# Attention output gets PSUM tiles of its own, and the row-maximum bias is transposed by a DMA

## What was changed

The 65 output columns go to two tiles of their own (`p_av`). Pass B waits for the second exponential of two heads before (`exp_done`), and no longer for the copy of the output; the output pass waits for the copy of the output of two heads before (`av_free`). The negated bound is written into a 128x128 bf16 tile whose other columns are zero, a DMA transposes all of it in SBUF, and 16 rows of the result go to DRAM as before.

```diff
--- before.py
+++ after.py
@@ -516,8 +516,10 @@
     s_rd = sb("s_rd", [128, 1], F32, st2)
     s_avs = [sb("s_avs0", [128, 65], F32, st2), sb("s_avs1", [128, 65], F32, st2)]
     p_A = [ps("p_A0", [128, 256], F32, st2), ps("p_A1", [128, 256], F32, st2)]
-    p_trb = ps("p_trb", [16, 128], BF16, st2)
     p_B = [ps("p_B0", [128, NJ * 128], F32, st2), ps("p_B1", [128, NJ * 128], F32, st2)]
+    p_av = [ps("p_av0", [128, 65], F32, st2), ps("p_av1", [128, 65], F32, st2)]
+    s_nbp = sb("s_nbp", [128, 128], BF16, st2)
+    s_nbTp = sb("s_nbTp", [128, 128], BF16, st2)
 
     bstride = 1 - J[0]
     st_p2 = {
@@ -531,7 +533,8 @@
         "nb4": [0, 0],
         "gd_store": [0, 0],
         "pA_guard": 0,
-        "trb_guard": 0,
+        "av_free": [0, 0],
+        "exp_done": [0, 0],
     }
 
     def p2_tile_loads(qt):
@@ -576,16 +579,13 @@
 
     def p2_passA_tail(qt):
         bi = qt & 1
-        V(lambda v, bi=bi: v.tensor_scalar_mul(s_nb[bi][:, :], s_b[bi][:, :], -1.0))
+        V(lambda v, bi=bi: v.tensor_scalar_mul(s_nbp[:, 0:16], s_b[bi][:, :], -1.0),
+          waits=[(qNB[bi ^ 1], qNB[bi ^ 1].n)])
         nb_ms = vC.n
-        T(lambda t, bi=bi: t.transpose(p_trb[:, :], s_nb[bi][:, :], s_id[:, :]),
-          incs=[(tM, 1)], waits=[(vC, nb_ms), (vC, st_p2["trb_guard"])])
-        trb_ms = tM.n
-        V(lambda v, bi=bi: v.tensor_copy(s_nbT[bi][:, :], p_trb[:, :]), waits=[(tM, trb_ms)])
-        nbT_ms = vC.n
-        st_p2["trb_guard"] = nbT_ms
-        DA(qNB[bi], lambda s, bi=bi: s.dma_start(d_nb.ap()[bi], s_nbT[bi][:, :]),
-           waits=[(vC, nbT_ms)])
+        DA(qNB[bi], lambda s: s.dma_start(s_nbTp[:, :], s_nbp[:, :], transpose=True),
+           waits=[(vC, nb_ms)])
+        DA(qNB[bi], lambda s, bi=bi: s.dma_start(d_nb.ap()[bi], s_nbTp[0:16, :]),
+           waits=[(qNB[bi], qNB[bi].n)])
         DA(qNB[bi], lambda s, bi=bi: s.dma_start(
             bass.AP(s_nb4[bi], 0, [[64 * H * 128, 2], [128, H], [1, 128]]),
             bass.AP(d_nb, bi * H * 128, [[0, 2], [128, H], [1, 128]])),
@@ -598,7 +598,7 @@
         g, r0 = h // 2, (h % 2) * 64
         pB = p_B[par]
         q3 = s_qt[bi][:, :].rearrange("p (c t) -> p c t", c=8)
-        fw = [(vC, st_p2["pB_free"][par]), (qNB[bi], st_p2["nb4"][bi])] +              ([(qMT, mt_q), (qQT[bi], st_p2["qld"][bi])] if h == 0 else [])
+        fw = [(sC, st_p2["exp_done"][par]), (qNB[bi], st_p2["nb4"][bi])] +              ([(qMT, mt_q), (qQT[bi], st_p2["qld"][bi])] if h == 0 else [])
         for bk in range(NJ // 4):
             T(lambda t, h=h, bk=bk, pB=pB, r0=r0, bi=bi: t.matmul(
                 pB[:, bk * 512:(bk + 1) * 512].rearrange("p (r q) -> p r q", r=4),
@@ -625,6 +625,8 @@
                waits=[(tM, st_p2["pb_ms"][h])] +
                      ([(vC, st_p2["mask_done"][par])] if hx == 0 else []))
             e_ms = sC.n
+            if hx == 1:
+                st_p2["exp_done"][par] = e_ms
             V(lambda v, h=h, par=par, hx=hx, HW2=HW2: v.tensor_tensor(
                 s_at[par][:, hx * HW2:(hx + 1) * HW2],
                 s_E[par][:, hx * HW2:(hx + 1) * HW2],
@@ -637,17 +639,17 @@
     def p2_av(qt, h):
         bi = qt & 1
         par = h & 1
-        pB = p_B[par]
         (at1, at2) = st_p2["at_ms"][h]
+        pav = p_av[par]
         for jj in range(NJ):
             ktile = HT + qt + J[jj]
             fw = ()
             if jj == 0:
-                fw = [(vC, at1)]
+                fw = [(vC, at1), (vC, st_p2["av_free"][par])]
             elif jj == NJ // 2:
                 fw = [(vC, at2)]
-            T(lambda t, jj=jj, ktile=ktile, h=h, pB=pB, par=par: t.matmul(
-                pB[:, 0:65],
+            T(lambda t, jj=jj, ktile=ktile, h=h, pav=pav: t.matmul(
+                pav[:, 0:65],
                 s_at[par][:, jj * 128:(jj + 1) * 128],
                 V4[:, ktile, h, :],
                 start=(jj == 0), stop=(jj == NJ - 1)),
@@ -655,15 +657,16 @@
               waits=fw)
         av_ms = tM.n
         st_p2["av_done_t"][par] = av_ms
-        V(lambda v, pB=pB, par=par: v.tensor_copy(s_avs[par][:, :], pB[:, 0:65]),
+        V(lambda v, pav=pav, par=par: v.tensor_copy(s_avs[par][:, :], pav[:, 0:65]),
           waits=[(tM, av_ms)])
-        st_p2["pB_free"][par] = vC.n
+        st_p2["av_free"][par] = vC.n
         V(lambda v, par=par: v.reciprocal(s_rd[:, :], s_avs[par][:, 64:65]),
           waits=([(qGT[bi], st_p2["gld"][bi]), (qGD[bi], st_p2["gd_store"][bi])] if h == 0 else []))
         V(lambda v, h=h, bi=bi, par=par: v.scalar_tensor_tensor(
             s_gd[bi][:, h * 64:(h + 1) * 64], s_avs[par][:, 0:64], s_rd[:, :],
             s_gtt[bi][:, h * 64:(h + 1) * 64], ALU.mult, ALU.mult))
 
+    V(lambda v: v.memset(s_nbp[:, :], 0.0))
     p2_tile_loads(0)
     for grp in range(4):
         p2_passA_grp(0, grp)
```

## The program it belongs to

```python
q, k, v = jnp.split(xn @ w_qkv, 3, axis=-1)            # 16 heads of 64
src = jnp.clip(t_idx[:, None] - offsets[None, :], 0, None)   # offsets 0..32, 48, ..., 1536
scores = jnp.einsum('bhnd,bhnod->bhno', q, k[:, :, src, :]) * scale + pos_bias
scores = jnp.where(invalid[None, None], -jnp.inf, scores)
out = jnp.einsum('bhno,bhnod->bhnd', jax.nn.softmax(scores, axis=-1), v[:, :, src, :])
x = x + out * sigmoid(xn @ w_gate + b_gate) @ w_out
```

## Baseline

| | us |
|---|---|
| median of 2 timed runs (5822.08 and 6163.24) | 5992.66 |
| the profiled execution's own time | 5666.02 |
| its span, slowest core | 5664.2 |
| PE busy | 4114.7 |
| DVE busy | 1072.6 |
| ACT busy | 617.4 |

### Its profile

One profiled execution on the slowest core, in us unless ns is written; L12 is line 12 of the kernel. 1 busy time (PEld: TensorE's weight loads), 2 busy tenths in 40 slices (PEclk: granted clock), 3 DMA queues, 4 the chain that ended last, 5 costly groups with the idle time before them and its releaser, 6 DMA issues.

```text
span 5664.2 us, 53744 instructions; the slowest of 8 cores (5636.7 to 5664.2 us)
## 1 busy us (share of the span) xinstructions
PE 4114.7 (73%) x20242; PEld 1880.9 (33%) x20242; DVE 1072.6 (19%) x2276; ACT 617.4 (11%) x802; POOL 194.0 (3%) x159
## 2 busy tenths in 40 slices
PE   0111668355555555557779889999999889999999
PEld 0000323122222222223334334444444334444444
DVE  0344323233333333340121020000001020000001
ACT  0000000022222222101100200000000200000000
POOL 0000000000000000000000010000000110000000
PEclk9655889555555555568889999999999999999999
DMA  3332131200000000222222575665557565555557
GB/s 53 73 80 59 23 72 33 38 12 12 7 12 12 12 12 8 62 75 41 41 49 98 88 92 66 79 79 78 77 75 135 88 90 75 75 75 75 75 75 141
DMA packets 493791, 342.58 MB, mean 60 GB/s; under 512 B 64563, under 2 KB 455732, under 8 KB 491492
## 3 DMA queue, kind: packets, MB, share of 16 engines
q0 software_dynamic: 384176, 219.69, 29.2%
q1 hardware_dynamic: 109364, 119.46, 7.4%
HBM read 513.56 MB, written 53.61 MB: 100 GB/s over the span
## 4 chain that ended last, share of the span: by engine, by line
PE 67%; DMA 10%; DVE 9%; ACT 6%; issue 4%; SPq 2%; DVEq 1%; ACTq 0%; POOLq 0%
PE p L947 42%; ACT s_E L623 5%; PE p_B L603 4%; PE p_B L612 4%; PE p_f L850 3%; PE p_f L831 3%; PE p_f L881 3%; PE p_gm L398 2%; DMA s_xb<-xT 2%; DVE s_at L628 2%; PE p_gm L460 2%; PE p_o L761 1%; DVE s_avs L658 1%; DVE s_b L570 1%; DMA s_w<-wqkv 1%
## 5 line engine op out<-in xcount | busy, mean ns | idle before, releaser
L947 PE MATMUL p<-s_hb,s_hs 128*128 128x512 bf16 x6144 | 1336.7, 380 | 48.8 <-DMA s_hs<-w1T 21.5
L947 PE MATMUL p<-s_ha,s_hs 128*128 128x512 bf16 x5120 | 1110.2, 380 | 35.6 <-DMA s_hs<-h1T 32.9
L947 PEld LDWEIGHTS p<-s_hb,s_hs 128*128 128x128 bf16 x6144 | 600.2, 98 | 785.4 <-issue 73.4
L947 PEld LDWEIGHTS p<-s_ha,s_hs 128*128 128x128 bf16 x5120 | 501.7, 98 | 644.0 <-issue 43.5
L603 PE MATMUL p_B<-s_nb,s_onesb 1*128 1x512 bf16 x512 | 258.0, 604 | 492.3 <-DVE s_rd L661 247.5
L623 ACT ACTIVATE s_E<-p_B 128x512 bf16<-128x512 f32 x512 | 305.8, 597 | 934.8 <-PE p_B L612 888.3
L1005 DVE SCALAR_TENSOR_TENSOR s_oo<-p,s_s,s_rr 128x1024 f32<-128x1024 f32 x16 | 20.5, 1284 | 1993.8 <-PE p L947 1902.7
L628 DVE TENSOR_TENSOR s_at<-s_E,s_MT 128x512 bf16<-128x512 bf16 x512 | 217.9, 426 | 670.6 <-ACT s_E L623 667.5
L308 PE MATMUL p_s<-s_xb,s_onescb 128*1 128x512 bf16 x56 | 24.2, 612 | 401.0 <-DMA s_xb<-xT 401.0
L612 PEld LDWEIGHTS p_B<-s_qt,s_K 64*128 64x128 bf16 x2048 | 196.2, 137 | 213.5 <-issue 213.5
L612 PE MATMUL p_B<-s_qt,s_K 64*128 64x128 bf16 x2048 | 263.9, 307 | 0.0
(11 more groups left out here) (100 smaller groups left out, 1951.7 us busy)
## 6 DMA issues: line engine op xcount, KB each, us to landing
s_hs<-h1T POOLq DMA_DIRECT2D x32, 2048.0 KB, 15.9
s_hs<-h2T POOLq DMA_DIRECT2D x32, 2048.0 KB, 16.0
s_hs<-w1T POOLq DMA_DIRECT2D x32, 512.0 KB, 5.9
s_hs<-w2T POOLq DMA_DIRECT2D x32, 512.0 KB, 5.8
s_hs<-w3T POOLq DMA_DIRECT2D x8, 2048.0 KB, 19.1
s_x<-xT SPq DMA_DIRECT2D x7, 2048.0 KB, 16.0
d_grep<-d_gtab SPq DMA_DIRECT2D x16, 512.0 KB, 28.2
d_r<-s_r SPq DMA_DIRECT2D x4, 2048.0 KB, 7.0
```

What stands on the lines that cost most here:

```text
L947: T(lambda t, o2=o2, kc=kc, b=b, pp=pp, src3=src3, sl3=sl3, n_kc=n_kc: t.matmul(pp[:, b * 512:(b + 1) * 512], sl3[:, kc, o2 * 128:(o2 + 1) ...
```

## A guess before measuring

The prediction took a closed ring through DVE's 65-column copy in the attention stage to bind, no engine being full: 5666 - 486 + 15 + 5 = 5200 us profiled-like, likeliest timed 5360 us, range 5110 to 5600.

## On the chip

New time over old: 0.9115, so faster.

The changed kernel takes 5172.73 us (median of 12 runs, 5147.11 to 5396.12) against 5749.3 us (median of 10, 5664.22 to 6163.24) before. The ratio is 0.9115, 95% interval 0.9069 to 0.9161: faster by 8.9%. The profiled execution took 5167.66 us, against 5666.02.

A forecast was written before the change was run, and what follows sets the result against it.

The forecast's parts named there:

- the copy's wait was a closed ring: Attention stage: bias and score matmuls wait for DVE's 65-column copy behind the present head's mask products; removing it saves 486.0 us.
- the DMA transpose shows only before the first tile: Attention stage: the DMA transpose hides in ten heads, 26 us, except before the first tile, about 5 us.
- the strongest way to a slower kernel: Attention stage: DMA transpose takes 75 us, a tile about 95 us instead of 78, time near 6270 us; slower 0.02.
- the PE transpose only that it goes: Attention stage: the PE transpose goes and a DMA transpose takes its place; no saving given.
- The forecast for an execution like the profiled one: Whole kernel: 5666 us less 486 for the waits, plus 15 for DVE and 5 for the DMA transpose, 5200 us.
- VectorE stands close behind TensorE and costs 15 us: Attention stage: DVE needs about 2.8 us a head, PE about 2.6, nearly level; 15 us taken back.
- the clock would not repay anything: Attention stage, granted clock 0.50: nothing granted for a rise of the clock.
- VectorE would swallow most of a rise: Attention stage: DVE, nearly level with PE, would mostly swallow a rise of the clock; nothing granted.
- The predicted time: Whole kernel: likeliest timed result 5360 us, range 5110 to 5600; faster by over 2% at chance 0.95.
- 160 us were added: Whole kernel: likeliest timed result 5360 us against 5200 profiled-like, as earlier timed runs lay 156 and 497 us above.

## Looking back

### Why the prediction was right, and where its numbers were off

Main cause. The matmuls that open a head waited for VectorE's copy of 65 output columns out of the score tile of two heads before, and that copy stood on VectorE behind the mask products of the present head, which need the exponentials of the present head. That closed a ring: the matmuls of one head could not start under the exponentials and products of the head before. A turn took 4.65 us, of which TensorE idled 2.12. With the columns in PSUM tiles of their own the wait is gone, the turn takes 2.48 us, and the attention stage 728.5 us instead of 1244.7. With that one wait put back and all else of the change kept, the kernel took 5702.67 us, 1.0043 of before: the wait is the gain.

- That the copy's wait was a closed ring on the path to the end, worth 245.4 + 240.6 = 486.0 us of TensorE's waiting: right. Both waits are gone. With the 40.4 us of the PE transpose (below), less 13.1 us of new waits for VectorE and 2.2 us for query loads, that is 511.1 of the 516.2 us by which the stage got shorter. Core 2's span fell by 509.7 us, and later stages only moved forward.
- That the DMA transpose shows only before the first tile, about 5 us: right, it was 3.2. The first bias matmuls waited 7.3 us for their rows instead of 4.1. From the issue of the DMA transpose to that of the store behind it 2.29 us pass (1434.88 to 1437.17), in rows of after:

```profile
1434.63 0.17 DVE L582 TENSOR_SCALAR s_nbp<-s_b 128x16 bf16<-128x16 f32 x1 [0.17 <-DVE s_at L630]
...
1434.88 1.13 SPq L585 DMA_TRANSPOSE s_nbTp<-s_nbp  x1
...
1437.17 0.34 SPq L587 DMA_DIRECT2D d_nb<-s_nbTp  x1
...
1438.59 0.50 SPq L589 DMA_DIRECT2D s_nb<-d_nb  x1
```

  and of before, where PE transposes (1902.41) and VectorE copies:

```profile
1902.41 0.26 PE L581 MATMUL p_trb<-s_id,s_nb 128*16 128x128 bf16 x1 [2.56 <-DVE s_nb L579]
...
1902.78 0.21 DVE L584 COPY s_nbT<-p_trb 16x128 bf16<-16x128 bf16 x1 [0.63 <-PE p_trb L581]
1903.07 0.32 SPq L587 DMA_DIRECT2D d_nb<-s_nbT  x1
...
1904.45 0.47 SPq L589 DMA_DIRECT2D s_nb<-d_nb  x1
```

  From the negation at 1434.63 to the last load's issue at 1438.59 it is 4.0 us, in a tile of about 45 us. That the DMA transpose would take 75 us, named as the strongest way to a slower kernel, was far off. The Trainium skill, Advanced Engine Details and Errata, section X-Bar Transpose (TRN2), says that transposing DMAs are as fast as ordinary ones. The trace bears that out only roughly: 2.29 us for the transpose, of 128x128 elements, against 1.38 us from store to load before and 1.42 after, for 16x128 elements. That is 1.6 times as long for eight times the elements, and no run here has a plain DMA of the same size.
- The prediction said of the PE transpose only that it goes, and gave its removal no price: this step failed. Its row of waits (PE for the negated bound, 40.4 us, 16 times) was left out of the sum. As long as the ring stands it is mostly hidden: the DMA transpose alone took 12.9 us off the stage and left the ratio at 0.9988. With the ring open it counts nearly in full: going from PE to DMA transpose was worth 36.6 us with one output tile. The forecast for an execution like the profiled one, 5666 - 486 + 15 + 5 = 5200 us, was so 32 us above the 5167.66 measured; with the 40.4 us taken off as well it would have been 5159.6, 8 us below.
- That VectorE stands close behind TensorE and costs 15 us: right about the closeness, and in the size by luck. TensorE's waits for the mask products and, in pass A, for VectorE rose from 18.8 + 3.9 to 19.7 + 16.1 us, 13.1 us more. But the 15 us were not worked out: the prediction put VectorE at 2.8 us a head, with six instructions, and TensorE at 2.6, and 0.2 us in 256 heads would be 51. A head outside pass A has five VectorE instructions. With half of the bias matmuls left out TensorE's busy time in the stage fell by 83.8 us and the stage by 20.4; VectorE then bound at 2.32 us a head, against a turn of 2.48 in the changed kernel.
- That the clock would not repay anything: right. It was 0.50, the 1.2 GHz level, at 55% and at 93% of busy time alike. The reason given, that VectorE would swallow most of a rise, was not put to the test, as no rise came.
- The predicted time, 5360 us against 5172.73 measured, was 187 us too high, and nearly all of that is one term: 160 us were added because the two timed runs of before lay 156 and 497 us above the profiled one. Ten of the twelve timed runs of the changed kernel lie within 60 us of its profiled one. Two runs were too few to take an offset from, and the profiled execution's own time was the better base.

### What to carry to other kernels

When each engine is busy about half of the time or less, follow one turn of the loop in the timeline: a wait whose releaser was itself released by the present turn closes a ring, and a small result parked in a large double buffer closes it for the whole buffer. Give the small result a buffer of its own, and look at what stands between two engines' queues next: an instruction of the fast engine that waits for the slow one in the middle of a turn (here the transpose) is mostly hidden in a closed ring (12.9 us gained by its removal) and costs nearly in full in an open one (36.6 us). Before one engine is thinned out further, count the gaps between the instructions of the next one: here VectorE bound once 0.16 us a head had been gained.

### What the runs showed of the hardware that was not expected

- The granted clock did not follow TensorE's busy share. In the stretch 1000 to 1010 us (projection of V, 128x512 matmuls back to back) it was 1.00; then came the idle time behind the masks, with PE busy 4.51 of 83 us (1010 to 1093); and in the attention stage it stayed at 0.50 from 1093 to 1823 us, with PE busy 676.26 of 730 us. In the first feed-forward, 2040 to 2200 us, it was 0.88 with PE busy 125.59 of 160 us, a lower share. The Trainium skill, TensorE: Matmul & The Clock Gate, section What's actually happening, says that the clock is set by how busy TensorE has been and that sustained activity opens the gate. The trace does not agree for this stage, if busy means the share of time in which matmuls run; the measurement decides. With half of the bias matmuls left out it was 0.50 as well (PE busy 592.47 of 709 us). What keeps it there stays open.
- A wait that is already fulfilled seems to cost something when it stands behind the one that binds. With the wait for the copy put back into the changed kernel, pass B had three waits in place of two. From the end of the copy to the bias matmuls 0.36 us passed (1864.69 to 1865.05), against 0.25 before (1857.82 to 1858.07), and the turn was 4.75 against 4.65 us; from 1300 to 1900 us most heads show 0.35 or 0.36 us, against 0.25 or 0.26. Against the kernel with the DMA transpose alone the stage is 23.5 us longer (1255.3 and 1231.8), 0.09 us in each of 256 heads. That it is the third wait is an inference: the two kernels differ also in where the 65 columns lie, and the output pass has one wait more.
